# Expert layers: four-byte operand halves become scaled float16 halves

## The chip, the cores and the metric

One core of a Trainium2 chip runs the whole program. The metric is the device time of one execution in microseconds, the median over runs. The profile names the engines PE (TensorE matmul), PEld (its weight loads), DVE (VectorE), ACT (ScalarE), POOL (GpSimd) and SP (SyncE, which here issues DMAs).

## What is computed

Two layers of attention and feed-forward over 8192 tokens of 256 numbers; the last part is a mixture of 8 experts, of which every token uses 2. The part that matters here is the two products of the experts:

```python
T = Bb * Ss                                    # 8192 tokens here
cap = int(K * CAP_FACTOR * ((T + E - 1) // E)) # 2048 places for each of E = 8 experts
...
h = jax.nn.relu(jnp.einsum('ecd,edh->ech', disp, w1) + b1[:, None, :])   # d = 256, h = 1024
out = jnp.einsum('ech,ehd->ecd', h, w2) + b2[:, None, :]
gathered = out[idx_k, loc_c]
y = jnp.einsum('tk,tkd->td', gates_k * valid, gathered)
```

## The kernel before

The program runs four stages one after another: `layers_phase`, `attend_phase`, `experts_phase`, `combine_phase`. The change lies in the third and, for the first two experts, at the end of the second.

**How an expert is tiled.** An expert's 2048 places are four chunks of 512 tokens. A turn is two experts (`u` = 0 and 1), so eight chunks; there are four turns, of which the first and last are written out and the middle two are one loop. The expert's weights `w1` and `w2` (each 2048 columns of float32 a partition) are loaded into buffer `u` and split: the high half is a rounded copy that ScalarE writes in a four-byte matmul format (`split_weights`, L2004), the low half is the difference, which VectorE subtracts (L2053). A product of two split operands is three matmuls: high x high, high x low, low x high (`product`, L1949).

**One chunk on each engine.** TensorE (`turn`, L1957) runs the first layer: for each of eight blocks `m` of the middle layer two times three matmuls of 512 columns into one of four PSUM banks `hb`. Then it transposes the next chunk's tokens into `tb` (L1946), and runs the second layer: for each of four tiles `t` of 128 tokens eight times three matmuls of 256 columns into one of two banks `ob` (L1984 to L1986). During the first tile it waits before block `m` for `hl` of that block (L1981), and before tile `t` for the output copy of tile `t - 2` (L1977).

ScalarE (L2010) writes `hh`, the rounded ReLU of each block, from `hb` with the bias `b1now`; then `xh`, the rounded half of the next chunk's tokens; in the third chunk of a turn (`c == NCH - 2`) the high weight halves of the second expert, in the seventh those of the next turn's first.

VectorE (L2060) runs for each block `h` (bias and ReLU in full, L2074) after `hh`, and `hl = h - hh` (L2077). Then, in this order: `xl`, the low half of the next chunk's tokens (`split_tokens`, L2040); in the third and seventh chunk the naming of the tokens to gather (`name_tokens`, L2046) and both low weight halves (L2058); then the four output copies `og = ob + b2now` (L2091), each after its tile. Its work is in this written order, and one wait holds all that follows.

**The queues.** SP (L1872) issues the weight loads of the next turn when the low halves in that buffer are done, and the loads of the token table when the outputs of that expert are sent. GpSimd gathers tokens and sends outputs by indirect DMA, three chunks apart (L1920). The first two experts' weights and tables are loaded during the last group of attention (`FirstLoads.load_all`, L1241); at the end of attention VectorE names the first tokens (L1816) and then handles attention's last output (L1817).

## Time and profile before

| what | us |
|---|---|
| median of three runs | 3219.13 (3217.91 to 3226.62) |
| profiled execution, span from first to last instruction | 3214.5 |
| median of the runs less that span | 4.6 |
| PE busy over the span | 2893.3 (90%) |
| DVE busy over the span | 2555.0 (79%) |
| ACT busy over the span | 2044.4 (64%) |

The busy shares are means over four stages with different limits. Matmuls are pipelined, so the duration drawn for one is longer than the distance to the next; for the time of a row of matmuls the starts are to be read.

### The profile page before, as it was taken

How to read it: one execution, taken by the hardware profiler on the slowest of the kernel's cores; microseconds unless marked ns; L12 is line 12 of the kernel's file. 1: busy time of each engine (PE TensorE's matmuls, PEld its weight loads, DVE VectorE, ACT ScalarE, POOL GpSimd, SP SyncE). 2: the span in 40 equal slices, each digit the busy share in tenths (PEclk: the TensorE clock that was granted, in tenths of full speed). 3: DMA queues.
4: the chain of work that ended last, by engine and by line, in shares of the span. 5: the costliest groups of instructions: out<-in, count | busy, mean ns of one | idle time of the engine just before them, and what ended most of it. 6: DMA issues, size and time to landing. Idle time of an engine off the chain costs nothing. (4 is left out here: it accounts for less than half of the span.)

```text
span 3214.5 us, 66525 instructions
## 1 busy us (share of the span) xinstructions
PE 2893.3 (90%) x26519; PEld 1757.1 (55%) x26520; DVE 2555.0 (79%) x3560; ACT 2044.4 (64%) x3430; POOL 674.3 (21%) x1035
## 2 busy tenths in 40 slices
PE   5888888872899999999999999999899999999987
PEld 3555555550334443344344434434388888888975
DVE  4888888877899999999999999999265665666567
ACT  2555555540699999999999999999732232333234
POOL 1333333341222322000000000000132343332300
PEclk9999999985899999999999999999999999999999
DMA  2223333325223112222220122202121222212349
GB/s 76 69 86 89 88 91 93 93 86 102 51 55 54 36 24 54 54 54 53 54 53 17 43 54 54 53 22 87 52 68 34 71 80 73 68 42 70 103 150 309
DMA packets 252583, 230.21 MB, mean 72 GB/s; under 512 B 60908, under 2 KB 234988, under 8 KB 252012
## 3 DMA queue, kind: packets, MB, share of 16 engines
q1 hardware_dynamic: 235896, 192.32, 22.9%
q0 software_dynamic: 16384, 33.64, 3.3%
q8 instruction: 215, 3.52, 0.5%
q14 instruction: 88, 0.72, 0.1%
HBM read 124.21 MB, written 101.06 MB: 70 GB/s over the span
## 5 line engine op out<-in xcount | busy, mean ns | idle before, releaser
L1746 ACT ACTIVATE at_ex<-at_so,keep_exp_scale 128x512 f32<-128x512 f32 (+1 forms) x2304 | 1336.3, 679 | 203.6 <-PE at_so L1582 115.8
L1784 DVE TENSOR_REDUCE at_best<-at_p 128x2 f32<-128x1024 f32 (+3 forms) x1280 | 1284.5, 1060 | 111.1 <-PE at_p L1602 80.9
L1621 PE MATMUL at_so<-at_qs,at_ks 50*128 50x512 f16 (+3 forms) x2560 | 734.3, 352 | 33.0 <-ACT at_ex L1746 32.6
L1602 PE MATMUL at_p<-at_ks,at_qs 48*128 48x512 f16 (+3 forms) x2560 | 681.4, 358 | 50.6 <-DVE at_best L1784 49.4
L1692 PE MATMUL at_so<-at_ex,at_vs 128*32 128x256 f32 (+2 forms) x8704 | 697.2, 392 | 0.0
L2020 ACT ACTIVATE e_hh<-e_hb,e_b1now 128x512 fp32r<-128x512 f32 x256 | 176.4, 689 | 519.0 <-PE e_hb L1954 504.6
L1621 PEld LDWEIGHTS at_so<-at_qs,at_ks 50*128 50x128 f16 x2560 | 208.2, 93 | 517.6 <-ACT at_ex L1746 339.4
L1257 POOL DMA_INDIRECT e_xg<-s_xn,e_token x128 | 143.4, 1121 | 1359.5 <-DVE e_token L1252 1235.0
L1984 PE MATMUL e_ob<-e_w2h,e_hh 128*128 128x256 f32 x1024 | 295.3, 288 | 15.1 <-DVE e_og L2091 15.1
L1986 PE MATMUL e_ob<-e_w2h,e_hl 128*128 128x256 f32 x1024 | 291.8, 285 | 0.0
L1985 PE MATMUL e_ob<-e_w2l,e_hh 128*128 128x256 f32 x1024 | 291.7, 285 | 0.0
L1692 PEld LDWEIGHTS at_so<-at_ex,at_vs 128*32 128x32 f32 x8704 | 171.5, 108 | 195.5 <-issue 139.2
L1602 PEld LDWEIGHTS at_p<-at_ks,at_qs 48*128 48x128 f16 x2560 | 204.4, 93 | 103.7 <-DVE at_best L1784 94.6
L2074 DVE TENSOR_SCALAR e_h<-e_hb,e_b1now 128x512 f32<-128x512 f32 x256 | 190.9, 746 | 56.3 <-ACT e_hh L2020 50.2
L2091 DVE TENSOR_TENSOR e_og<-e_ob,e_b2now 128x256 f32<-128x256 f32 x128 | 53.7, 424 | 227.8 <-PE e_ob L1986 227.4
L1984 PEld LDWEIGHTS e_ob<-e_w2h,e_hh 128*128 128x128 f32 x1024 | 198.5, 194 | 16.9 <-DVE e_og L2091 16.5
L1952 PE MATMUL e_hb<-e_xh,e_w1h 128*128 128x512 f32 x512 | 200.7, 392 | 6.8 <-DVE e_xl L2043 3.7
L1953 PE MATMUL e_hb<-e_xl,e_w1h 128*128 128x512 f32 x512 | 200.3, 391 | 0.0
L1954 PE MATMUL e_hb<-e_xh,e_w1l 128*128 128x512 f32 x512 | 200.1, 391 | 0.0
L1985 PEld LDWEIGHTS e_ob<-e_w2l,e_hh 128*128 128x128 f32 x1024 | 198.7, 194 | 0.0
L1986 PEld LDWEIGHTS e_ob<-e_w2h,e_hl 128*128 128x128 f32 x1024 | 198.5, 194 | 0.0
L2077 DVE TENSOR_TENSOR e_hl<-e_h,e_hh 128x512 fp32r<-128x512 f32 x256 | 177.2, 692 | 8.8
(267 smaller groups left out, 4498.6 us busy)
## 6 DMA issues: line engine op xcount, KB each, us to landing
s_v<-a_v SPq DMA_DIRECT2D x64, 256.0 KB, 3.0
s_qk<-a_part SPq DMA_DIRECT2D x128, 128.0 KB, 2.4
at_vs<-s_v SPq DMA_DIRECT2D x32, 512.0 KB, 10.3
s_eo<-at_empty SPq DMA_DIRECT2D x16, 1024.0 KB, 7.6
e_w<-w SPq DMA_DIRECT2D x16, 1024.0 KB, 7.7
f_rows<-s_eo SPq DMA_DIRECT2D x32, 512.0 KB, 8.0
at_qs<-s_qk SPq DMA_DIRECT2D x96, 128.0 KB, 4.4
at_ks<-s_qk SPq DMA_DIRECT2D x96, 128.0 KB, 7.2
```

Of the source, the lines that this page charges most:

```text
L1602: last = pe.matmul(out, qs[rows, buf, p, qt * P:(qt + 1) * P], ks[rows, buf, p, ch * SEG:ch * SEG + w], start=True, stop=ch != qc)
L1621: last = pe.matmul(so[:, v % NST, at:at + w], ks[rows, r, p, kt * P:(kt + 1) * P], qs[rows, r, p, q0:q0 + w], start=True, stop=not diag)
L1692: last = pe.matmul(ob[h * HW:(h + 1) * HW, q0:q0 + w], vs[:, r, kt, h * HW:(h + 1) * HW], ex[:, (G * x + h) % NE, at:at + w], start=(kt == ...
L1746: ev.done(act.activation(ex[:, v % NE, 0:width], so[:, v % NST, 0:width], ACT.Exp, scale=keep["exp_scale"][:, 0:1]), "ex")
L1784: last = dve.tensor_reduce(best[:, row:row + PAIRS * TT + 1:PAIRS * TT, ch], p1[:, at % NP1, :, to:to + w], AX, ALU.max)
L1952: pe.matmul(out, ah, bh, start=(j == 0), stop=False)
L1953: pe.matmul(out, ah, bl, start=False, stop=False)
L1954: last = pe.matmul(out, al, bh, start=False, stop=(j == len(pairs) - 1))
L1984: pe.matmul(out, high, w2h[:, u, m, :], start=(m == 0), stop=False)
L1985: pe.matmul(out, high, w2l[:, u, m, :], start=False, stop=False)
L1986: last = pe.matmul(out, low, w2h[:, u, m, :], start=False, stop=(m == HC - 1))
L2074: ev.done(dve.tensor_scalar(h[:, m % 2], hb[:, m % NH, :], b1now[:, u, m:m + 1], 0.0, ALU.add, ALU.max), "hraw")
```

## The change

Tokens, weights and the middle layer are held as two float16 parts in place of two four-byte parts. Since float16 has a narrow exponent range, each is multiplied by a power of two before it is split: tokens by a constant, each expert's weights and middle layer by powers found from the largest magnitudes of `w1`, `b1` and `w2`. `first_sizes` and `second_sizes` take the maxima on VectorE, `spread_sizes` brings them to all partitions by two DMAs through DRAM (the second waits for the first), and `find_scales` works out the powers in eleven steps on VectorE, each waiting for the one before. Subtractions become multiply and subtract, `hh` gets a scale beside its bias, and the output copy a scale beside its addition. The maxima and scales of the next turn's experts stand between `split_tokens` and the output copies of chosen chunks; those of the first two experts stand ahead of attention's last output. SP's loop is written in another order, with the spreading in it.

```diff
+TOKEN_LIFT = 2.0 ** 10
...
+        self.sev = Events(nc, ctx, "es", dict(stat=3, sent=1, spread=1, scale=11), {"sent", "spread"},
+                          {"stat", "sent", "spread", "scale"})
...
+    def first_sizes(self, dve, e, u):
+        self.sev.done(dve.tensor_reduce(self.stat[:, u, 0:1], self.w1[:, u].rearrange("p k h -> p (k h)"), AX, ALU.max,
+                                        apply_absolute_value=True), "stat")
+
+    def second_sizes(self, dve, e, u):
+        self.sev.done(dve.tensor_reduce(self.stat[:, u, 1:2], self.b1[:, bass.ds(e, 1)].rearrange("p o h -> p (o h)"), AX, ALU.max,
+                                        apply_absolute_value=True), "stat")
+        self.sev.done(dve.tensor_reduce(self.stat[:, u, 2:3], self.w2[:, u].rearrange("p k d -> p (k d)"), AX, ALU.max,
+                                        apply_absolute_value=True), "stat")
+
+    def spread_sizes(self, sp, e, u):
+        self.sev.wait(sp, "stat", e, 3)
+        self.sev.done(sp.dma_start(self.dram["sizes"][u].rearrange("(p k) -> p k", k=3), self.stat[:, u]), "sent")
+        self.sev.wait(sp, "sent", e, 1)
+        self.sev.done(sp.dma_start(self.spread[:, u], self.dram["sizes"][u].partition_broadcast(P)), "spread")
+
+    def find_scales(self, dve, e, u):
+
+        done = [0]
+
+        def then(ins):
+            done[0] += 1
+            self.sev.done(ins, "scale")
+            self.sev.wait(dve, "scale", e, done[0])
+
+        widest, power, fall = self.widest[:, u], self.power[:, u], self.fall[:, u]
+        up, down = self.up[:, u].bitcast(F32), self.down[:, u].bitcast(F32)
+        b1 = self.b1[:, bass.ds(e, 1)].rearrange("p o h -> p (o h)")
+        self.sev.wait(dve, "spread", e, 1)
+        then(dve.tensor_reduce(widest, self.spread[:, u].rearrange("p (q k) -> p k q", k=3), AX, ALU.max))
+        then(dve.scalar_tensor_tensor(out=self.widest[:, u, 1:2], in0=self.widest[:, u, 0:1], scalar=float(D), in1=self.widest[:, u, 1:2],
+                                      op0=ALU.mult, op1=ALU.add))
+        then(dve.tensor_scalar(power, widest.bitcast(I32), 23, None, ALU.arith_shift_right))
+        then(dve.tensor_scalar(fall, power, 64.0, -14.0, ALU.max, ALU.add))
+        then(dve.tensor_scalar(power, fall, -1.0, 254.0, ALU.mult, ALU.add))
+        then(dve.tensor_scalar(self.down[:, u], fall, float(1 << 23), None, ALU.mult))
+        then(dve.tensor_scalar(self.up[:, u], power, float(1 << 23), None, ALU.mult))
+        then(dve.tensor_scalar(self.b1sum[:, u], b1, up[:, 0:1], TOKEN_LIFT, ALU.mult, ALU.mult))
+        then(dve.tensor_scalar(self.b1act[:, u], b1, up[:, 1:2], None, ALU.mult))
+        then(dve.tensor_scalar(self.shrink[:, u:u + 1], down[:, 0:1], up[:, 1:2], 1.0 / TOKEN_LIFT, ALU.mult, ALU.mult))
+        then(dve.tensor_scalar(self.restore[:, u:u + 1], down[:, 1:2], down[:, 2:3], None, ALU.mult))
...
+                for u in range(2):
+                    soon.spread_sizes(sp, u, u)
...
+                dve.wait_ge(soon.consts, 48)
+                for u in range(2):
+                    dve.wait_ge(soon.pev.sem[f"w{u}"], 32)
+                    soon.first_sizes(dve, u, u)
+                    soon.second_sizes(dve, u, u)
+                for u in range(2):
+                    soon.find_scales(dve, u, u)
...
-        w1h = sb("w1h", [P, 2, DC, HID], F32R)
-        w2h = sb("w2h", [P, 2, HC, D], F32R)
-        w1l = sb("w1l", [P, 2, DC, HID], F32R)
-        w2l = sb("w2l", [P, 2, HC, D], F32R)
-        xh = sb("xh", [P, DC, SEG], F32R)
-        xl = sb("xl", [P, DC, SEG], F32R)
+        w1h = sb("w1h", [P, 2, DC, HID], F16)
+        w2h = sb("w2h", [P, 2, HC, D], F16)
+        w1l = sb("w1l", [P, 2, DC, HID], F16)
+        w2l = sb("w2l", [P, 2, HC, D], F16)
+        xh = sb("xh", [P, DC, SEG], F16)
+        xl = sb("xl", [P, DC, SEG], F16)
...
-        hh = sb("hh", [P, HC, SEG], F32R)
-        hl = sb("hl", [P, HC, SEG], F32R)
+        hh = sb("hh", [P, HC, SEG], F16)
+        hl = sb("hl", [P, HC, SEG], F16)
...
-                def turn(i):
-                    for u in range(2):
-                        xev.wait(sp, "wl", 2 * i + u, 2)
-                        sp.sem_inc(passed, 1)
-                        soon.load_weights(sp, i + 1, u)
-                    for u in range(2):
-                        for k in range(2):
-                            pev.wait(sp, f"out{k}", i * (TURN // 2) + (u + 1) * NCH // 2, 0)
-                        sp.sem_inc(passed, 1)
-                        soon.load_table(sp, i + 1, u)
-
-                with sp.Fori(0, NTURN - 1) as i:
-                    turn(i)
+                def next_weights(i, u):
+                    xev.wait(sp, "wl", 2 * i + u, 2)
+                    sp.sem_inc(passed, 1)
+                    soon.load_weights(sp, i + 1, u)
+
+                def next_table(i, u):
+                    for k in range(2):
+                        pev.wait(sp, f"out{k}", i * (TURN // 2) + (u + 1) * NCH // 2, 0)
+                    sp.sem_inc(passed, 1)
+                    soon.load_table(sp, i + 1, u)
+
+                def turn(i, first):
+                    next_weights(i, 0)
+                    if not first:
+                        next_table(i - 1, 1)
+                    next_weights(i, 1)
+                    soon.spread_sizes(sp, 2 * i + 2, 0)
+                    next_table(i, 0)
+                    soon.spread_sizes(sp, 2 * i + 3, 1)
+
+                turn(0, True)
+                with sp.Fori(1, NTURN - 1) as i:
+                    turn(i, False)
+                next_table(NTURN - 2, 1)
...
-                        ev.done(act.activation(xh[:, k, :], tb[:, k, :], ACT.Copy), "xh")
+                        ev.done(act.activation(xh[:, k, :], tb[:, k, :], ACT.Copy, scale=TOKEN_LIFT), "xh")
...
+                    soon.sev.wait(act, "scale", 2 * i + u, 11)
                     for j, (dst, src) in enumerate(((w1h, w1), (w2h, w2))):
                         if not which or j in which:
-                            xev.done(act.activation(dst[:, u], src[:, u], ACT.Copy), "wh")
+                            scale = soon.up[:, u, 2 * j:2 * j + 1].bitcast(F32)
+                            xev.done(act.activation(dst[:, u], src[:, u], ACT.Copy, scale=scale), "wh")
...
-                        if c % NCH == 0:
-                            xev.wait(act, "now", 2 * i + u, 2)
                         for m in range(HC):
                             ev.wait(act, "h", n, m + 1)
                             if m == 0:
                                 ev.wait(act, "o", n, 0)
-                            ev.done(act.activation(hh[:, m, :], hb[:, m % NH, :], ACT.Relu, bias=b1now[:, u, m:m + 1]), "hh")
+                            ev.done(act.activation(hh[:, m, :], hb[:, m % NH, :], ACT.Relu, bias=soon.b1act[:, u, m:m + 1],
+                                                   scale=soon.shrink[:, u:u + 1]), "hh")
...
-                        ev.done(dve.tensor_tensor(xl[:, k, :], tb[:, k, :], xh[:, k, :].bitcast(F32), ALU.subtract), "xl")
+                        ev.done(dve.scalar_tensor_tensor(out=xl[:, k, :], in0=tb[:, k, :], scalar=TOKEN_LIFT, in1=xh[:, k, :],
+                                                         op0=ALU.mult, op1=ALU.subtract), "xl")
...
-                        xev.done(dve.tensor_tensor(low[:, u], w[:, u], high[:, u].bitcast(F32), ALU.subtract), "wl")
+                        scale = soon.up[:, u, 2 * j:2 * j + 1].bitcast(F32)
+                        xev.done(dve.scalar_tensor_tensor(out=low[:, u].rearrange("p k n -> p (k n)"), in0=w[:, u].rearrange("p k n -> p (k n)"),
+                                                          scalar=scale, in1=high[:, u].rearrange("p k n -> p (k n)"),
+                                                          op0=ALU.mult, op1=ALU.subtract), "wl")
...
-                            xev.done(dve.tensor_copy(b1now[:, u:u + 1], b1[:, at(i, u)]), "now")
                             xev.done(dve.tensor_copy(b2now[:, u:u + 1], b2[:, at(i, u)]), "now")
-                            xev.wait(dve, "now", 2 * i + u, 2)
+                            xev.wait(dve, "now", 2 * i + u, 1)
                         for m in range(HC):
                             ev.wait(dve, "hh", n, m + 1)
                             ev.wait(dve, "hl", n, max(m - 1, 0))
-                            ev.done(dve.tensor_scalar(h[:, m % 2], hb[:, m % NH, :], b1now[:, u, m:m + 1], 0.0,
+                            ev.done(dve.tensor_scalar(h[:, m % 2], hb[:, m % NH, :], soon.b1sum[:, u, m:m + 1], 0.0,
                                                       ALU.add, ALU.max), "hraw")
                             ev.wait(dve, "hraw", n, m + 1)
-                            ev.done(dve.tensor_tensor(hl[:, m, :], h[:, m % 2], hh[:, m, :].bitcast(F32),
-                                                      ALU.subtract), "hl")
+                            ev.done(dve.scalar_tensor_tensor(out=hl[:, m, :], in0=h[:, m % 2], scalar=soon.shrink[:, u:u + 1],
+                                                             in1=hh[:, m, :], op0=ALU.mult, op1=ALU.subtract), "hl")
                         if c < TURN - 1 or more:
                             split_tokens(n + 1)
+                        if c == 1 and not first:
+                            soon.find_scales(dve, 2 * i + 1, 1)
                         if c == NCH - 2:
                             name_tokens(i, 1)
                             split_weights(i, 1)
+                        if c == 3 and more:
+                            pev.wait(dve, "w0", i + 1, 2)
+                            soon.first_sizes(dve, 2 * i + 2, 0)
+                        if c == 4 and more:
+                            soon.second_sizes(dve, 2 * i + 2, 0)
+                        if c == 5 and more:
+                            soon.find_scales(dve, 2 * i + 2, 0)
+                            pev.wait(dve, "w1", i + 1, 2)
+                            soon.first_sizes(dve, 2 * i + 3, 1)
                         if c == TURN - 2 and more:
                             name_tokens(i + 1, 0)
                             split_weights(i + 1, 0)
+                        if c == TURN - 1 and more:
+                            soon.second_sizes(dve, 2 * i + 3, 1)
                         for t in range(TT):
                             ev.wait(dve, "o", n, t + 1)
                             if t == 0 and (c >= 2 or not first):
                                 pev.wait(dve, f"out{c % 2}", i * (TURN // 2) + c // 2, 0)
-                            ev.done(dve.tensor_tensor(og[:, c % 2, t, :], ob[:, t % 2, 0:D], b2now[:, u], ALU.add), "oc")
+                            ev.done(dve.scalar_tensor_tensor(out=og[:, c % 2, t, :], in0=ob[:, t % 2, 0:D], scalar=soon.restore[:, u:u + 1],
+                                                             in1=b2now[:, u], op0=ALU.mult, op1=ALU.add), "oc")
```

## Rows read from the trace of the kernel before

**Rows 1.** Stretches, busy us: length, PE, PEld, DVE, ACT, POOL; then PEclk, DMA share, GB/s.
```profile
2277.60:2309.00 31.40, 30.59 (x313) 10.42 (x306) 0.00 (x0) 29.93 (x53) 7.61 (x8) 0.97 0.14 39
2314.30:3092.00 777.70, 755.83 (x4864) 690.48 (x4864) 479.71 (x742) 240.01 (x336) 262.67 (x247) 0.99 0.21 68
```

**Rows 2.** Timeline of TensorE, one plain chunk: start us, duration us, engine, line, operation.
```profile
2831.63 0.40 PE L1952 MATMUL e_hb<-e_xh,e_w1h 128*128 128x512 f32 x1
...
2842.54 1.04 PE L1946 MATMUL e_tb<-e_ident,e_xg 128*128 128x128 f32 x8
2843.34 0.36 PE L1984 MATMUL e_ob<-e_w2h,e_hh 128*128 128x256 f32 x1
...
2854.93 0.40 PE L1952 MATMUL e_hb<-e_xh,e_w1h 128*128 128x512 f32 x1
```

**Rows 3.** Timeline of VectorE in the same chunk.
```profile
2834.11 0.75 DVE L2074 TENSOR_SCALAR e_h<-e_hb,e_b1now 128x512 f32<-128x512 f32 x1 [1.85 <-ACT e_hh L2020]
...
2835.51 0.75 DVE L2074 TENSOR_SCALAR e_h<-e_hb,e_b1now 128x512 f32<-128x512 f32 x1
...
2844.62 0.69 DVE L2077 TENSOR_TENSOR e_hl<-e_h,e_hh 128x512 fp32r<-128x512 f32 x1
2845.23 1.28 DVE L2043 TENSOR_TENSOR e_xl<-e_tb,e_xh 128x512 fp32r<-128x512 f32 x2
2846.49 0.42 DVE L2091 TENSOR_TENSOR e_og<-e_ob,e_b2now 128x256 f32<-128x256 f32 x1
```

**Rows 4.** Timeline of VectorE, then TensorE, around a split's wait; idle time before in brackets.
```profile
2480.32 0.17 DVE L1252 TENSOR_SCALAR e_token<-e_table 128x16 int32<-128x16 int32 x1
...
2485.01 0.75 DVE L2091 TENSOR_TENSOR e_og<-e_ob,e_b2now 128x256 f32<-128x256 f32 x2
...
2483.03 0.28 PE L1986 MATMUL e_ob<-e_w2h,e_hl 128*128 128x256 f32 x1
2485.48 0.39 PE L1984 MATMUL e_ob<-e_w2h,e_hh 128*128 128x256 f32 x1 [2.17 <-DVE e_og L2091]
```

**Rows 5.** Waits of the expert stage: who for whom, us in total, times, longest.
```profile
PE e_ob L1984 <- DVE e_og L2091: 15.1, 7, 2.2
```

**Rows 6.** Stretches as in 1, right after two split waits; PEclk is the granted clock.
```profile
2388.90:2391.90 3.00, 3.00 (x16) 3.00 (x16) 0.00 (x0) 0.00 (x0) 2.17 (x3) 0.50 0.82 261
2485.60:2489.00 3.40, 3.40 (x29) 3.40 (x30) 0.50 (x2) 0.00 (x0) 2.49 (x4) 1.00 0.29 82
```

**Rows 7.** Timeline of TensorE: starts of the third chunk and the next, third turn.
```profile
2757.81 0.40 PE L1952 MATMUL e_hb<-e_xh,e_w1h 128*128 128x512 f32 x1
...
2785.03 0.40 PE L1952 MATMUL e_hb<-e_xh,e_w1h 128*128 128x512 f32 x1
```

**Rows 8.** Timeline of TensorE, first stage: products with two-byte operands.
```profile
309.07 1.47 PE L515 MATMUL a_pb<-a_wf_piece,a_xq 128*128 128x256 bf16 x12
```

**Rows 9.** Groups by line and shape, VectorE and ScalarE: busy us, mean ns, idle before.
```profile
L1784 DVE TENSOR_REDUCE at_best<-at_p 128x2 f32<-128x1024 f32 x896 | 1048.7, 1220 | 85.2 <-PE at_p L1602 80.9
...
L924 DVE SCALAR_TENSOR_TENSOR a_z<-a_pb,a_in_scale,a_fbias 128x512 f32<-128x512 f32 x32 | 24.0, 751 | 13.4 <-PE a_pb L515 12.7
...
L939 DVE SCALAR_TENSOR_TENSOR a_ez<-a_sc,a_z 128x512 f32<-128x512 f32 x32 | 22.1, 692 | 23.0 <-PE a_sc L530 21.8
...
L2058 DVE TENSOR_TENSOR e_w1l<-e_w,e_w1h 128x2048 fp32r<-128x2048 f32 x8 | 18.3, 2293 | 6.6 <-ACT e_w1h L2008 6.2
...
L643 ACT ACTIVATE a_xn<-a_x,a_offset,a_rstd 128x256 f32<-128x256 f32 x128 | 66.3, 591 | 10.3 <-POOL a_offset L344 10.3
...
L2194 ACT ACTIVATE f_second<-f_rows,keep_gate 128x256 f32<-128x256 f32 x64 | 27.2, 499 | 25.1 <-DMA f_rows<-s_eo 25.1
```

**Rows 10.** Timeline of VectorE, first stage: two dependent small steps.
```profile
79.80 0.17 DVE L858 TENSOR_SCALAR a_veps<-a_mv 128x4 f32<-128x4 f32 x1
80.00 0.17 DVE L861 TENSOR_SCALAR a_seed<-a_veps 128x4 int32<-128x4 int32 x1
```

**Rows 11.** One line's instructions: minimum, median, maximum ns, first and last start.
```profile
L933 DVE SCALAR_TENSOR_TENSOR a_z<-a_ez,a_z x16: 1225/2821/2822, 71.2 to 683.3; 128x1024 f32<-128x1024 f32 x16
```

More of the change, by code:

```diff
@@ L63 @@
 LIFT = 2.0 ** 15
+TOKEN_LIFT = 2.0 ** 10
+HC = HID // P
 RSQRT_MAGIC = 0x5F3759DF
@@ L1215, in sb @@
             return ctx.enter_context(nc.sbuf_tensor("e_" + name, shape, dt))
-        HC = HID // P
         self.ident = sb("ident", [P, P])
@@ L1225, in __init__ @@
         self.xg = sb("xg", [P, 2, TT, D])
+        self.stat = sb("stat", [P, 2, 3])
+        self.spread = sb("spread", [P, 2, P * 3])
+        self.widest = sb("widest", [P, 2, 3])
+        self.power = sb("power", [P, 2, 3], I32)
+        self.up = sb("up", [P, 2, 3], I32)
+        self.fall = sb("fall", [P, 2, 3], I32)
+        self.down = sb("down", [P, 2, 3], I32)
+        self.b1sum = sb("b1sum", [P, 2, HC])
+        self.b1act = sb("b1act", [P, 2, HC])
+        self.shrink = sb("shrink", [P, 2])
+        self.restore = sb("restore", [P, 2])
+        self.sev = Events(nc, ctx, "es", dict(stat=3, sent=1, spread=1, scale=11), {"sent", "spread"},
+                          {"stat", "sent", "spread", "scale"})
         self.pev = Events(nc, ctx, "ew", dict(w0=2, w1=2, t0=1, t1=1, g0=TT, g1=TT, out0=TT, out1=TT),
                           {"w0", "w1", "t0", "t1", "g0", "g1", "out0", "out1"}, {"g0", "g1", "out0", "out1"})
-        self.xev = Events(nc, ctx, "ex", dict(now=2, wh=2, wl=2, named=1), set())
+        self.xev = Events(nc, ctx, "ex", dict(now=1, wh=2, wl=2, named=1), set())
         self.consts = ctx.enter_context(nc.semaphore("e_consts"))
@@ L1828, in ps @@
             return ctx.enter_context(nc.psum_tensor("e_" + name, shape, dt))
-        HC = HID // P
         NCH = CAP // SEG
@@ L1834, in experts_phase @@
         table, token, xg = soon.table, soon.token, soon.xg
-        w1h = sb("w1h", [P, 2, DC, HID], F32R)
-        w2h = sb("w2h", [P, 2, HC, D], F32R)
-        w1l = sb("w1l", [P, 2, DC, HID], F32R)
-        w2l = sb("w2l", [P, 2, HC, D], F32R)
-        xh = sb("xh", [P, DC, SEG], F32R)
-        xl = sb("xl", [P, DC, SEG], F32R)
+        w1h = sb("w1h", [P, 2, DC, HID], F16)
[4 more added lines that the diff above has]
+        xl = sb("xl", [P, DC, SEG], F16)
         h = sb("h", [P, 2, SEG])
-        hh = sb("hh", [P, HC, SEG], F32R)
-        hl = sb("hl", [P, HC, SEG], F32R)
+        hh = sb("hh", [P, HC, SEG], F16)
+        hl = sb("hl", [P, HC, SEG], F16)
         og = sb("og", [P, 2, TT, D])
         b2now = sb("b2now", [P, 2, D])
-        b1now = sb("b1now", [P, 2, HC])
         tb = ps("tb", [P, DC, SEG])
@@ L2289 @@
     ("v", (NGROUPS, M, G * HW), F32), ("logits", (P, NT, E), F32), ("table", (NSLOT + TOPK * T, 1), I32),
-    ("y", (T, D), F32), ("eo", (2 * NSLOT, D), F32),
+    ("y", (T, D), F32), ("eo", (2 * NSLOT, D), F32), ("sizes", (2, P * 3), F32),
 ]
```

## The prediction

> **What bounds the kernel now.** I read the busy times by stage first. The change lies in the expert stage, 777.7 us of the 3214.5 us span, in which TensorE is busy for 755.8 us and VectorE for 479.7 us [rows 1]. So TensorE sets this stage, and what matters is when it starts a matmul, not how long one is drawn. I therefore read the timeline of TensorE over one chunk of 512 tokens in which nothing is split (the sixth of the third turn). Its first layer (48 matmuls of 512 columns) takes 2842.54 - 2831.63 = 10.91 us, or 0.227 us each; the eight transposes 0.80; the second layer (96 matmuls of 256 columns) 2854.93 - 2843.34 = 11.59, or 0.120 us each, the first 0.08 longer; the chunk 23.30 us [rows 2]. 32 such chunks are 745.6 us. Next comes VectorE in the same chunk: its first `h` starts 2.48 us after the chunk, the next one 1.40 later, the last `hl` starts at 2844.62 and ends 0.69 later, 13.68 us into the chunk; two `xl` and the first output copy follow, the copy at 14.86 [rows 3]. TensorE wants the last `hl` before matmul 22 of the second layer, at 10.91 + 0.80 + 0.08 + 21 x 0.12 = 14.31. VectorE is therefore only 0.6 us ahead in each chunk.
>
> The rest of the stage is waits. In the third and seventh chunk of a turn VectorE subtracts two weight halves before it copies outputs. There it names tokens at 2480.32, copies at 2485.01, and TensorE stands between 2483.03 and 2485.48 for want of an output bank [rows 4]: 2.45 less one interval plus a slower first matmul, 2.43 us. It happens 7 times, and nothing else on VectorE holds TensorE for long [rows 5]. After some of these waits the granted clock falls to 0.50 (1.2 GHz): from 2388.9 to 2391.9 only 16 matmuls ran, where 29 ran in 3.4 us at 1.00 (2.4 GHz) after another such wait [rows 6]. A chunk with the lower clock takes 2785.03 - 2757.81 = 27.22 us [rows 7], without it 23.30 + 2.43 = 25.73: the clock costs 1.5. Three of the seven waits show it, those of the third chunk in the first three turns. Chunks, waits and clock make 745.6 + 17.0 + 4.5 = 767.1 us; the 10.6 us that are left of the stage are its start, with a first chunk partly at the lower clock, and TensorE's loop branches. The change touches neither, and I keep them.
>
> **The matmuls.** Formats change, counts do not. The float16 operands are not in this stage's trace; the nearest row has two-byte operands, a 128x128 weight and 256 columns: twelve in 1.47 us, of which the last is 0.27, so (1.47 - 0.27) / 11 = 0.109 us apart [rows 8]. I take 0.109 for 256 columns and, as 256 columns more cost 0.227 - 0.120 = 0.107 [rows 2], 0.216 for 512. Ends: 0.120 and 0.227 (no gain), and 0.107 and 0.214, the columns alone. By themselves these would save 48 x 0.011 + 96 x 0.011 = 1.6 us a chunk, 50 us in all.
>
> **VectorE ahead of the second layer.** Most of that gain does not arrive. `hl` becomes a multiply and subtract with a scalar per partition. Such an instruction of 128x512 takes 751 ns where the one with a constant takes 692 [rows 9]; today's `hl` is 0.69 [rows 3]. Ends: 0 and +59 ns. I take +50, as the output is narrower. The pace of one `h` and one `hl` was (10.51 - 0.79) / 7 = 1.389 us (first `h` to last `hl` start, less one `h` with its hand-over) [rows 3] and becomes 1.439. ScalarE's `hh` gets a scale per partition beside its bias: 591 ns with two such operands against 499 with one [rows 9], +0.09; the first product is ready 6 x 0.011 = 0.065 sooner. So the first `h` starts at 2.50 and the last `hl` ends at 2.50 + 7 x 1.439 + 0.79 + 0.74 = 14.10 us. TensorE is there at 10.36 + 0.80 + 0.08 + 21 x 0.109 = 13.53 and waits 0.6. From 14.15 on, 75 matmuls of 0.109 remain: the chunk ends at 22.35, I say 22.4. 32 chunks: 716.8 us, 28.8 less than before, not 50.
>
> **VectorE behind it.** Between the last `xl` and the first output copy more work is queued, and TensorE waits for that copy before its third output tile. Without extras VectorE is free at 15.2 and the copy (with a scalar, 0.48) is done at 15.76; TensorE wants it at 14.15 + 0.33 + 24 x 0.109 = 17.10. So the cover is 1.34 us; the same reckoning for before gives 2.25, and the work of 4.7 then costs the 2.4 seen. What is longer than 1.34 stalls TensorE. Pieces: a subtract of 2048 columns takes 2.29 us, 2.21 to the next start; with a scalar 2.26. A maximum over 1024 columns takes 1.22 [rows 9], over 2048 then 2.2. A small dependent step starts 0.20 after the one before [rows 10], with a scalar per partition some 0.26; `find_scales` is one maximum over 384 (0.6), six small steps and four with scalars: 0.6 + 1.2 + 1.05 = 2.85. It waits for each of its own results and everything later on VectorE is queued behind. By chunk of a turn, work and stall: second `find_scales` 2.85, 1.5 (not in the first turn); third and seventh name and split, 0.2 + 2 x 2.26 = 4.7, 3.4 each; fourth 2.2, 0.9; fifth 2.34, 1.0; sixth 2.85 + 2.2 = 5.05, 3.7; eighth 2.34, 1.0. The last turn has only the second and third chunk's. Sum: 13.4 + 2 x 14.9 + 4.9 = 48.1 us, against 17.0 before.
>
> **The clock.** Ten of these stalls are 3.4 to 3.7 us, longer than any of the seven of before, of which three brought 1.2 GHz. I count nine of ten at 1.5: 13.5. Ends: three of ten (4.5) and ten (15).
>
> **What I cost at nothing.** The first two experts' maxima and scales go before attention's last output on VectorE: 2 x (4.6 + 2.85) = 14.9 us, with two chained DMAs between. VectorE is idle there for 31.4 us [rows 1], which covers it; without the cover it would be 15 us. SP's queue has only that last output behind the new transfers. In later turns SP waits for an expert's maxima, then for one small DMA, then issues the spread; behind these stand the table and weight loads. The scales are used a chunk later (some 20 us), and weights loaded at the start of a turn are first read in its fourth chunk. The gathers start from the naming, which comes some 0.5 us later in its chunk. ScalarE's longer splits end before VectorE wants them. The bias copy that goes stood in idle time.
>
> **Sum.** 716.8 + 48.1 + 13.5 + 10.6 = 789.0 against 777.7: +11.3 us. The profiled span is 3214.5, 4.6 below the median of the runs, 3219.1; the difference is added to the median: 3230.4 us.
>
> **Rivals.**
> (a) Not slower: the scalar operand lengthens `hl` by nothing, in every one of the 256 steps in which VectorE leads TensorE. Each ns there is 0.256 us, so 50 ns are 12.8 us: 3217.6. The point at which it decides is +5 ns, where the kernel is as fast as before. For it speaks that a narrower output may shorten the write; the 751 ns row speaks against.
> (b) The clock falls after three of ten stalls, as before: 9 us less, 3221.4. Together with (a): 3208.6, faster.
> (c) The change does not do what it says: float16 matmuls are issued no faster than the present ones. Then 75 x 0.011 = 0.8 us a chunk return, 26 us, of which some 6 come back as cover: 3251. The two-byte row speaks against.
> (d) `hl` and the weight splits run at less than half rate. The same kind of instruction, two float32 operands in SBUF, took 1225 ns at best and 2821 at the median in the first stage [rows 11], where GpSimd computes beside it; in the expert stage GpSimd only issues DMAs. At 2.3 times, `hl` adds 0.9 us to each of 256 steps and the splits 6 us an expert: 230 + 48, some 3500 us.
> The Trainium skill (Vector Engine (DVE) Microarchitecture Reference, section 7, Points that are easy to get wrong) says that such an instruction with two SBUF sources that aren't bf16 runs at half throughput; by this rule `hl` would gain 0.53 us and the kernel be near 3400. The row's best of 1225 ns for 1024 columns, the rate of other instructions, disagrees.
> (e) A wait takes the place of work: the two chained DMAs arrive after VectorE asks. It decides from some 15 us of delay in a chunk; 5 us more in each of six uses would be 30 us: 3261.
>
> **How the numbers follow.** Forecast 0.53, (a) 0.13, (b) 0.19, (a) with (b) 0.08, (c) 0.02, (d) 0.03, (e) 0.02. The measurement tells about 0.3% (9.7 us) from no change. The forecast's own range, 3222 to 3240 with the stalls uncertain by 0.4 us each, lies partly inside that, about 0.09 of its 0.53. Faster: (a) with (b) and a little of (a), 0.09. Same: 0.12 + 0.19 + 0.09 = 0.40. Slower: the rest, 0.51. The range takes in (a), (b), and the longer stalls, and leaves out (a) with (b) at its low end and (c) to (e): 3211 to 3248.
>
> **What would show it.** Second-layer matmuls 0.109 us apart; plain chunks of 22.4 us with a wait of 0.6 before the 22nd matmul of the second layer; `hl` 0.74 us long; `find_scales` near 2.85; stalls of 0.9 to 3.7 ahead of the third output tile in six or seven chunks of a full turn; a granted clock of 0.50 after most of the long ones; the end of attention unmoved. The prediction is wrong if plain chunks are near 22.0 or over 23, if stalls are absent, or if VectorE waits for the spread.

## The result and the profile after

The changed kernel takes 3234.08 us (median of six runs, 3231.18 to 3239.72), the kernel before 3220.47 in the same measurement (six runs, 3217.91 to 3226.62): a ratio of 1.0043 with a 95% interval from 1.0032 to 1.0055. It is slower by 13.6 us; the forecast was 11.3 more, and 3230.4 us.

The profiled execution of the changed kernel spans 3237.1 us, 22.6 more than the one of before. Of these, 3.4 us arise in attention, where only the scale work of the first two experts is new, and 1.3 in the last stage, where the code is the same; the experts take 17.9 more. The medians are only 13.6 apart, since the two profiled executions lie on either side of theirs: the changed kernel's took 3238.87 us, 4.8 above its median, and the one of before some 4 below, if its time exceeds its span of 3214.5 by the 1.8 us of the changed kernel's. The stretches of the changed kernel, the last 31.6 us of VectorE's idle time before the experts and the expert stage, with the columns of [rows 1]:

```profile
2281.10:2312.70 31.60, 30.77 (x314) 10.56 (x306) 14.27 (x30) 30.04 (x53) 7.63 (x8) 0.99 0.29 52
2317.67:3113.28 795.61, 727.01 (x4864) 485.76 (x4864) 540.34 (x818) 264.27 (x336) 267.71 (x247) 0.97 0.22 67
```

In the stage, TensorE is busy 28.8 us less for the same 4864 matmuls (755.83 before), and VectorE 60.6 us more (479.71 before), with 76 more instructions. The stage is longer all the same, so TensorE's waits grew by more than its work shrank. In the first stretch VectorE now works 14.27 us in what was idle time.

**A plain chunk**, the sixth of the last turn. TensorE's timeline, which answers to [rows 2]:

```profile
3046.66 0.38 PE L2026 MATMUL e_hb<-e_xh,e_w1h 128*128 128x512 f16 x1
3046.88 0.38 PE L2027 MATMUL e_hb<-e_xl,e_w1h 128*128 128x512 f16 x1
...
3057.02 1.04 PE L2020 MATMUL e_tb<-e_ident,e_xg 128*128 128x128 f32 x8
3057.89 0.27 PE L2058 MATMUL e_ob<-e_w2h,e_hh 128*128 128x256 f16 x1
3058.00 0.27 PE L2059 MATMUL e_ob<-e_w2l,e_hh 128*128 128x256 f16 x1
...
3060.70 0.28 PE L2058 MATMUL e_ob<-e_w2h,e_hh 128*128 128x256 f16 x1 [0.35 <-DVE e_hl L2155]
...
3068.90 0.38 PE L2026 MATMUL e_hb<-e_xh,e_w1h 128*128 128x512 f16 x1
```

and VectorE's in the same chunk, which answers to [rows 3]:

```profile
3048.97 0.75 DVE L2152 TENSOR_SCALAR e_h<-e_hb,e_b1sum 128x512 f32<-128x512 f32 x1 [1.62 <-ACT e_hh L2094]
3049.75 0.75 DVE L2155 SCALAR_TENSOR_TENSOR e_hl<-e_h,e_shrink,e_hh 128x512 f16<-128x512 f32 x1
3050.42 0.75 DVE L2152 TENSOR_SCALAR e_h<-e_hb,e_b1sum 128x512 f32<-128x512 f32 x1
...
3059.89 0.75 DVE L2155 SCALAR_TENSOR_TENSOR e_hl<-e_h,e_shrink,e_hh 128x512 f16<-128x512 f32 x1
3060.57 1.28 DVE L2118 SCALAR_TENSOR_TENSOR e_xl<-e_tb,e_xh 128x512 f16<-128x512 f32 x2
3061.76 0.47 DVE L2182 SCALAR_TENSOR_TENSOR e_og<-e_ob,e_restore,e_b2now 128x256 f32<-128x256 f32 x1
```

The first layer takes 3057.02 - 3046.66 = 10.36 us (10.91 before), 0.216 for each of 48 matmuls; two second-layer matmuls start 0.11 apart (0.12 before). Then TensorE stands before the 22nd matmul of the second layer: VectorE's last `hl` starts at 3059.89 and ends at 3060.64, and the matmul starts at 3060.70. VectorE's pace for one `h` and one `hl` is 3050.42 - 3048.97 = 1.45 us (1.39 before). The chunk takes 3068.90 - 3046.66 = 22.24 us, in the loop some 0.1 more; before it took 23.30.

**A chunk with extra work**, the sixth of the second turn, on VectorE's timeline:

```profile
2661.34 0.66 DVE L1294 TENSOR_REDUCE e_widest<-e_spread 128x3 f32<-128x384 f32 x1
2662.03 0.16 DVE L1295 SCALAR_TENSOR_TENSOR e_widest<-e_widest 128x1 f32<-128x1 f32 x1
...
2664.02 0.21 DVE L1305 TENSOR_SCALAR e_restore<-e_down 128x1 f32<-128x1 f32 x1
2664.27 2.29 DVE L1266 TENSOR_REDUCE e_stat<-e_w 128x1 f32<-128x2048 f32 x1
2666.48 0.87 DVE L2182 SCALAR_TENSOR_TENSOR e_og<-e_ob,e_restore,e_b2now 128x256 f32<-128x256 f32 x2
```

and on TensorE's, the end of the second output tile and the start of the third:

```profile
2663.13 0.27 PE L2060 MATMUL e_ob<-e_w2h,e_hl 128*128 128x256 f16 x1
2667.01 0.28 PE L2058 MATMUL e_ob<-e_w2h,e_hh 128*128 128x256 f16 x1 [3.61 <-DVE e_og L2182]
```

The eleven steps of `find_scales` run from 2661.34 to the next instruction at 2664.27, 2.93 us; the maximum takes it to 2666.48; only then does the first output copy run, and TensorE, which had issued its last matmul at 2663.13, goes on at 2667.01. Right behind it the granted clock is low (columns of [rows 6]):

```profile
2668.00:2670.50 2.50, 2.50 (x14) 1.79 (x12) 0.00 (x0) 0.00 (x0) 0.00 (x0) 0.50 0.00 0
```

The waits of the whole stage (who for whom, us in total, times, longest) answer to [rows 5]:

```profile
PE e_ob L2058 <- DVE e_og L2182: 43.5, 22, 3.6
PE e_ob L2058 <- DVE e_hl L2155: 14.8, 31, 0.9
PE e_hb L2026 <- issue: 6.2, 2, 3.3
```

The waits for output copies grew from 15.1 us in 7 places to 43.5 in 22. The wait for `hl` is new, 14.8 us in total and in nearly every chunk. The third row is TensorE at the two starts of the loop's turns: 3.1 us before (1.53 and 1.55), 6.2 now.

### The profile page after: what moved, and what is told of

Read it like the earlier page. It is cut to its first block and busy times, and to the rows that moved or that the text cites. A ratio compares the mean times of both kernels' runs of the same rounds, so it can differ in the third digit from the quotient of the medians.

```text
span 3237.1 us, 66699 instructions
## 1 busy us (share of the span) xinstructions
PE 2862.3 (88%) x26519; PEld 1551.1 (48%) x26520; DVE 2630.0 (81%) x3664; ACT 2070.0 (64%) x3430; POOL 680.6 (21%) x1035
## 5 line engine op out<-in xcount | busy, mean ns | idle before, releaser
L2094 ACT ACTIVATE e_hh<-e_hb,e_b1act,e_shrink 128x512 f16<-128x512 f32 x256 | 199.2, 778 | 515.6 <-PE e_hb L2028 515.6
L2058 PE MATMUL e_ob<-e_w2h,e_hh 128*128 128x256 f16 x1024 | 288.4, 282 | 58.5 <-DVE e_og L2182 43.5
L2059 PE MATMUL e_ob<-e_w2l,e_hh 128*128 128x256 f16 x1024 | 287.8, 281 | 0.0
L2060 PE MATMUL e_ob<-e_w2h,e_hl 128*128 128x256 f16 x1024 | 287.6, 281 | 0.0
L2152 DVE TENSOR_SCALAR e_h<-e_hb,e_b1sum 128x512 f32<-128x512 f32 x256 | 190.9, 746 | 55.6 <-ACT e_hh L2094 49.5
L2026 PE MATMUL e_hb<-e_xh,e_w1h 128*128 128x512 f16 x512 | 195.4, 382 | 10.1 <-issue 6.2
L2155 DVE SCALAR_TENSOR_TENSOR e_hl<-e_h,e_shrink,e_hh 128x512 f16<-128x512 f32 x256 | 192.5, 752 | 9.0
L2027 PE MATMUL e_hb<-e_xl,e_w1h 128*128 128x512 f16 x512 | 195.3, 381 | 0.0
L2028 PE MATMUL e_hb<-e_xh,e_w1l 128*128 128x512 f16 x512 | 195.1, 381 | 0.0
L1640 PE MATMUL at_so<-at_identb,at_query_mask 64*128 64x64 bf16 x2048 | 178.2, 190 | 0.6 <-issue 0.6
## 6 DMA issues: line engine op xcount, KB each, us to landing
at_vs<-s_v SPq DMA_DIRECT2D x32, 512.0 KB, 10.6
```

The costliest lines, as they stand in the source:

```text
L1640: return pe.matmul(out[:, half * HALF:(half + 1) * HALF], mask[rows, half, :], identb[rows, rows], start=False, stop=last)
L2026: pe.matmul(out, ah, bh, start=(j == 0), stop=False)
L2027: pe.matmul(out, ah, bl, start=False, stop=False)
L2058: pe.matmul(out, high, w2h[:, u, m, :], start=(m == 0), stop=False)
L2059: pe.matmul(out, high, w2l[:, u, m, :], start=False, stop=False)
L2060: last = pe.matmul(out, low, w2h[:, u, m, :], start=False, stop=(m == HC - 1))
```

## The experiments

My theory after the result: the format itself saves time, and three things give it back: the scalar operand in `hl`, which makes VectorE late at the 22nd matmul of each chunk; the scale work queued ahead of the output copies; and the low clock behind the long waits. The rivals: the format is worth little; the clock or TensorE's loop starts are what costs; or the extra work costs by its amount, wherever it stands. The kernel before took 3219.2 and 3219.62 us in the two groups of runs; ratios are to these.

**The format alone.** Into the kernel before:

```diff
-        hl = sb("hl", [P, HC, SEG], F32R)
+        hl = sb("hl", [P, HC, SEG], F16)
...
-                            ev.done(dve.tensor_tensor(hl[:, m, :], h[:, m % 2], hh[:, m, :].bitcast(F32),
+                            ev.done(dve.tensor_tensor(hl[:, m, :], h[:, m % 2], hh[:, m, :],
```

and so for the other seven tiles of halves.

> The kernel before with its operand halves in float16 and nothing else: no scales, no maxima, subtractions as they were (small values lose digits). Theory (the gain of the format is cut by VectorE's lead): plain chunks of 21.9 to 22.0 us with a wait of some 0.2 before the 22nd matmul of the second layer, in place of 23.30; seven split waits of 3.2 to 3.3 us in place of 2.43, each with the clock at 1.2 GHz after it; about 3190 us, 30 less than before. Rival (the matmuls set the time): chunks of 21.7, split waits as before, 50 less, 3170.

Measured: 3180.02 us, ratio 0.9872 [0.9856, 0.9889], between the two expectations. Plain chunks take 21.71 to 21.84 us and have no wait before the 22nd matmul, so in them the rival was right and the theory wrong: without the scalars, TensorE's own pace sets their time. That is some 1.5 us in each of 32, or 48. TensorE's waits in the stage:

```profile
PE e_ob L1984 <- DVE e_og L2091: 20.2, 7, 2.9
```

The seven waits of TensorE behind a weight split (split waits from here on) grew from 15.1 us [rows 5] to 20.2, because TensorE now arrives sooner, and the clock fell behind five of them in place of three. So the format is worth 39 us, of 48 in plain chunks. The changed kernel stands 54 us above this one: that is the price of the scaling.

**The scalar in `hl`.** Into the changed kernel:

```diff
-                            ev.done(dve.scalar_tensor_tensor(out=hl[:, m, :], in0=h[:, m % 2], scalar=soon.shrink[:, u:u + 1],
+                            ev.done(dve.scalar_tensor_tensor(out=hl[:, m, :], in0=h[:, m % 2], scalar=2.0 ** -30,
```

> The changed kernel with a constant in place of the scalar per partition in hl (the middle layer's low half is wrong by this, its work is not). Theory: hl takes 692 ns in place of 752, the wait before the 22nd matmul shrinks by 8 x 0.06 = 0.48 us, a plain chunk from 22.3 to 21.85, the kernel by 15 us to 3219. Rival (the wait there has another cause, ScalarE's longer hh or the hand-over): the wait and the time stay, 3234.

Measured: 3219.86 us, ratio 1.0001 [0.9991, 1.0011], 14.2 us under the changed kernel, as the theory had it. The group of `hl` by line and shape (busy us, mean ns, idle before), first in this kernel:

```profile
L2155 DVE SCALAR_TENSOR_TENSOR e_hl<-e_h,e_hh 128x512 f16<-128x512 f32 x256 | 177.1, 692 | 8.7
```

and in the changed kernel:

```profile
L2155 DVE SCALAR_TENSOR_TENSOR e_hl<-e_h,e_shrink,e_hh 128x512 f16<-128x512 f32 x256 | 192.5, 752 | 9.0
```

A scalar that is read per partition costs 60 ns, a constant none, with the same number of columns, formats and places. Plain chunks fall to 21.75 to 21.83 us, and the wait for `hl` from 14.8 us to this:

```profile
PE e_ob L2058 <- DVE e_hl L2155: 2.0, 3, 0.9
```

32 chunks that are 0.55 us shorter would make 17.6, where the medians show 14.2. What makes up the difference isn't shown: the clock fell behind six of the ten long waits in this profile, and the runs lie 13.5 us apart (3212.81 to 3226.28).

**The scale work in the turns.** The maxima, `find_scales` and the spreads inside the turns are taken out:

```diff
-                        if c == 1 and not first:
-                            soon.find_scales(dve, 2 * i + 1, 1)
...
-                        if c == 5 and more:
-                            soon.find_scales(dve, 2 * i + 2, 0)
...
-                    soon.sev.wait(act, "scale", 2 * i + u, 11)
+                    soon.sev.wait(act, "scale", u, 11)
```

> The changed kernel without the maxima and scales inside the turns: experts 2 to 7 are scaled as experts 0 and 1 (SP's spreading goes with them, so the weight load also leaves the loop branch). Theory: the waits at the third output tile go in the second, fourth, fifth, sixth and eighth chunks (24.5 us by the profile) and with them the low clock after the sixth (7) and the slower branches (4.5): 36 us less, 3198. Rival (this work only fills time that TensorE spends otherwise waiting): under 10 less.

Measured: 3199.42 us, ratio 0.9939 [0.9923, 0.9956]: 34.7 us under the changed kernel, as expected. The waits of its stage:

```profile
PE e_ob L2056 <- DVE e_og L2167: 21.5, 7, 3.1
PE e_ob L2056 <- DVE e_hl L2153: 15.0, 32, 0.9
```

Only the seven split waits are left, and the wait for `hl` is as before. The clock fell behind one of the seven, though each is as long (3.34 us from matmul to matmul) as in the changed kernel, where it fell behind all. The profiled execution took 3194.71 us, 4.7 under the median, so its count of one need not be that of every run.

The two parts, 14.2 and 34.7, make 48.9 of the 54 us by which scaling burdens the format.

**The clock by itself.** While TensorE waits at the third output tile, it multiplies into a bank of `hb` that is free then; the sums are thrown away.

```diff
+                            if t == 2 and (c == 2 or (more and c in (5, 6))):
+                                for _ in range(34 if c == 5 else 29):
+                                    pe.matmul(hb[:, 0, 0:D], hh[:, 0, 0:P], w2h[:, u, 0, :], start=True, stop=True)
```

> The changed kernel with matmuls of no use (29, 34 and 29 of 256 columns, into a free bank) that TensorE runs while it waits for the third output tile in the third, sixth and seventh chunks. Theory (the low clock follows TensorE's idle time and its price is real): the granted clock stays at 1.00 in these ten chunks, each ends 1.5 to 2.7 us sooner, 19 us in all, 3215; the waits for VectorE themselves stay. Rival (the recorded clock does not set the time there, VectorE does): no change, 3234.

Measured: 3218.09 us, ratio 0.9992 [0.9983, 1.0002], 16.0 us under the changed kernel with more work, where 19 had been expected. TensorE's timeline and the stretch right behind it, in the sixth chunk of the third turn:

```profile
2855.93 3.87 PE L2053 MATMUL e_hb<-e_w2h,e_hh 128*128 128x256 f16 x34
```

```profile
2862.00:2864.90 2.90, 2.90 (x29) 2.61 (x27) 0.48 (x1) 0.00 (x0) 0.00 (x0) 1.00 0.00 0
```

The waits are as long as ever, but the clock stays at 2.4 GHz behind all ten: 29 matmuls in 2.90 us, where the changed kernel's row above has 14 in 2.50. Chunk by chunk the ten are 1.4 to 2.7 us shorter than the changed kernel's, 18.3 us together. Behind both starts of the loop's turns the clock fell in this kernel, behind one in the changed one, which takes some of that back. So the clock's price is shown, not argued.

**The same work in another place.** The splits and scale work stand behind the first and second output copy, with nothing left out:

```diff
-                        if c == NCH - 2:
-                            name_tokens(i, 1)
-                            split_weights(i, 1)
...
                             ev.done(dve.scalar_tensor_tensor(out=og[:, c % 2, t, :], in0=ob[:, t % 2, 0:D], scalar=soon.restore[:, u:u + 1],
                                                              in1=b2now[:, u], op0=ALU.mult, op1=ALU.add), "oc")
+                            if t == 0:
+                                if c == 1 and not first:
+                                    soon.find_scales(dve, 2 * i + 1, 1)
+                                if c == NCH - 2:
+                                    split_weights(i, 1, 0)
...
+                            if t == 1:
+                                if c == NCH - 2:
+                                    split_weights(i, 1, 1)
```

> The changed kernel with all the extra work of VectorE (weight halves, maxima, scales) behind the first or second output copy of its chunk, where VectorE otherwise waits for TensorE, in place of ahead of the first. Theory (place, not amount, costs the time): the waits at the third tile (47 us) and the low clock after them (19) go, nothing comes instead, since a copy may be 2.6 us late before TensorE wants its bank: 66 us less, 3168. Rival (VectorE has no room there and the work comes out as later waits, at the fourth tile or at the next chunk's first layer): no more than half of that, 3200.

Measured: 3171.27 us, ratio 0.9852 [0.9835, 0.9868]: 62.8 us under the changed kernel and 1.5% under the one of before. VectorE in a third chunk, where both halves are split:

```profile
2383.15 0.48 DVE L2167 SCALAR_TENSOR_TENSOR e_og<-e_ob,e_restore,e_b2now 128x256 f32<-128x256 f32 x1
2383.54 2.34 DVE L2135 SCALAR_TENSOR_TENSOR e_w1l<-e_w,e_up,e_w1h 128x2048 f16<-128x2048 f32 x1
2385.80 0.48 DVE L2167 SCALAR_TENSOR_TENSOR e_og<-e_ob,e_restore,e_b2now 128x256 f32<-128x256 f32 x1
2386.20 2.34 DVE L2135 SCALAR_TENSOR_TENSOR e_w2l<-e_w,e_up,e_w2h 128x2048 f16<-128x2048 f32 x1
2388.45 0.48 DVE L2167 SCALAR_TENSOR_TENSOR e_og<-e_ob,e_restore,e_b2now 128x256 f32<-128x256 f32 x1
```

and TensorE's waits in its stage:

```profile
PE e_ob L2058 <- DVE e_hl L2155: 16.4, 33, 0.9
PE e_hb L2026 <- issue: 5.4, 2, 2.8
```

Each piece of 2.3 us now fits between two copies, which are wanted about 2.6 us apart. The row for output copies is gone, all chunks but those at the start of the stage and of the loop's turns take 22.2 to 22.4 us, and the clock falls behind none of these, only behind one start of the loop's turns. The work costs by its place, not by its amount.

**The same in the kernel before.** To compare the two formats without split waits, the kernel before got its splits in the same places:

```diff
                             ev.done(dve.tensor_tensor(og[:, c % 2, t, :], ob[:, t % 2, 0:D], b2now[:, u], ALU.add), "oc")
+                            if t < 2 and c == NCH - 2:
+                                split_weights(i, 1, t)
+                            if t < 2 and c == TURN - 2 and more:
+                                split_weights(i + 1, 0, t)
```

> The kernel before with its weight subtractions behind the first and second output copy. Theory: its seven waits of 2.43 us and the three falls of the clock go, 21 us less, 3198; the distance from this kernel to the changed one with the work moved (3168) is then what float16 gives where no work is in the way: 30 us, about 1 us a chunk. Rival: the moved work comes out elsewhere, 3219.

Measured: 3196.04 us, ratio 0.9927 [0.9911, 0.9944], with plain chunks of 23.30 us throughout. The two kernels without split waits are 24.8 us apart, where 30 had been expected: the plain chunks give (23.30 - 22.35) x 32 = 30, and some 5 us of it go at the loop's starts. The chunks that end there exceed a plain one by 2.2 and 1.7 us here and by 2.8 and 3.0 in the changed kernel's version, and the chunks behind them by 0.1 and 0.4 here and by 1.4 and 2.1 there, the first of these two at the low clock.

**TensorE's loop starts.** The changed kernel holds SP's table wait behind the first weight load, so that at the turn of the loop other transfers run than before. To see whether that lengthens the starts of the turns:

```diff
-                    next_weights(i, 0)
                     if not first:
                         next_table(i - 1, 1)
+                    next_weights(i, 0)
                     next_weights(i, 1)
```

> The changed kernel with SP waiting for the table of the second expert before it loads the next weights of the first, so that the 2 MB load starts after TensorE's loop branch and not just before it. Theory (the branch has to fetch instructions through the DMA engines and the weight load is in its way): TensorE's idle time at the two branches falls from 3.3 and 2.9 us to the 1.5 of before, and the low clock after the second goes: 4 to 5 us less, 3230. Rival (the branch waits for something else, such as VectorE's later end of the turn): 3.3 and 2.9 stay.

Measured: 3231.68 us, ratio 1.0037 [1.0023, 1.0051], about what was expected, but not for the reason given. The first start exceeds a plain chunk by 3.4 us as in the changed kernel (3.5); the second by 2.5 in place of 3.15. The order of the queue explains at most a small part of these starts. The low clock behind the second start is gone, as the theory had it (the chunk there takes 22.34 us in place of 23.66). In this profile the clock also fell behind nine of the ten long waits and not ten, at 1.5 to 1.7 us each and never 2.6, with the same waits.

Over all kernels here the excess lay between 1.7 and 4.1 us. The DMA packets in the traces narrow the search. At both starts in all ten profiles, the first matmul of the new turn starts 1.7 to 2.2 us after a packet of 16 KB has landed on queue q8, whose kind the profile gives as instruction, however long the start takes. Before, that packet landed within 0.1 us of the start of the old turn's last matmul; in the changed kernel it landed 1.8 and 1.4 us after it, and the packet ahead of it took 2.3 to 2.7 us in place of 0.9 to 1.0. So TensorE seems to stand there for its next instructions. What makes them late isn't shown: transfers of data ran between the two matmuls in the changed kernel (some 0.9 MB) and none before, but the run above took most of them away and its first start stayed as long.

**The last wait.** With the work behind the copies, only the wait for `hl` is left. Here the products with `hh` of the first two output tiles all go first, and those with `hl` after them (together with the order of the run before):

```diff
+                        for t in range(2):
+                            for m in range(HC):
+                                if t == 0:
+                                    ev.wait(pe, "hh", n, m + 1)
+                                highs(t, m)
+                        for t in range(2):
+                            for m in range(HC):
+                                if t == 0:
+                                    ev.wait(pe, "hl", n, m + 1)
+                                last = low(t, m)
+                            ev.done(last, "o")
```

> The changed kernel with the work moved behind the copies, SP's table wait ahead of the weight load, and the second layer's order changed: for the first two output tiles TensorE runs all products with hh first and those with hl after them. Theory (the wait before the 22nd matmul is VectorE's lead alone): hl is wanted 39 matmuls into the second layer, some 15.5 us into the chunk, when it has been done since 14.1; the wait goes, plain chunks fall from 22.35 to 21.75, 18 us less than with the work moved alone, near 3148. Rival: the first copy, which now comes later, holds the third tile instead, and chunks stay above 22.

Measured: 3160.0 us, ratio 0.9817 [0.9801, 0.9833], the best version here, 12 us short of what was expected. TensorE's waits in its stage:

```profile
PE e_hb L2026 <- issue: 7.9, 2, 4.0
...
PE e_ob L2052 <- DVE e_og L2181: 3.1, 6, 0.6
```

The row for `hl` is gone, and plain chunks take 21.71 us, 0.6 less than in the version with the work behind the copies: 20 us over 32. Of these, 2.5 go at the loop's starts (4.1 us over a plain chunk each), and 4.2 in the six chunks with `find_scales`, 0.6 to 0.8 longer each: the first output copy comes later after this order, and what is queued behind it ends later. That leaves 13.3; the profiled executions are 12.8 apart and the medians 11.3.

## Why the prediction was right or wrong

The terms of its sum beside the profile of the changed kernel:

| term | forecast, us | measured, us |
|---|---|---|
| 32 plain chunks | 716.8 | 715.2 |
| waits ahead of the third output tile | 48.1 | 47.0 |
| low clock | 13.5 | 19.6 |
| start of the stage and loop starts | 10.6 | 13.8 |
| stage | 789.0 | 795.6 |

The clock is the 18.3 us of the ten chunks against the version with filled waits, and 1.3 behind one loop start; the waits are TensorE's gaps less one interval; the plain chunks are what is left, 22.35 us each.

**The matmuls** were right: 0.216 and 0.109 us apart, from the row with two-byte operands [rows 8]. Rival (c), no faster, fell.

**VectorE ahead of the second layer** was right: `hl` takes 752 ns (+50 forecast, +60 measured against 692), `hh` 778 against 689 (+0.09 forecast), the wait before the 22nd matmul 0.5 to 0.7 us, the plain chunk 22.24 to 22.42. Rival (a), a scalar that costs nothing, fell; its price, given as 12.8 us, is 14.2 in the run with a constant.

**VectorE behind it** was right but for one term: the second chunk's wait was put at 1.5 us and measured 1.87 in the loop (1.58 in the last turn). The others, forecast and measured: third and seventh chunk 3.4 and 3.23, fourth 0.9 and 0.82, fifth and eighth 1.0 and 0.89, sixth 3.7 and 3.77. `find_scales`, put at 2.85, took 2.93.

**The clock** was mis-sized for the profiled execution. "I count nine of ten at 1.5" was the step: it fell behind all ten, cost 1.4 to 1.7 us at eight of them, and behind two of the sixth chunk's waits it stayed low for longer and cost 2.6 to 2.7 each. In the run with the other queue order, with the same waits, it was nine of ten at 1.5 to 1.7, which is what had been forecast; so the size of this miss may differ from execution to execution. The row of 1.5 came from waits of 2.45 us [rows 4]; nothing in the trace of before had a wait as long as these. Rival (b), three of ten, fell. But that all long waits bring it isn't so either: one of seven in the version without the scale work, with the same 3.34 us.

**The loop starts** were wrong: "The change touches neither, and I keep them" of the 10.6 us. They exceed a plain chunk by 3.5 and 3.15 us now, by 1.7 each before. Of all steps this is the one with no working behind it. The longer starts go with a later landing of a packet of instructions; why it lands later, the runs don't settle.

**What was costed at nothing** held, but for the end of attention and, it may be, SP's new order, which puts other transfers at the loop's starts. VectorE's 14.27 us ahead of attention's last output lie in the stretch in which it was idle [rows 1]. Attention ended 3.4 us later in the profiled run, though its unchanged end had been forecast; that work is an unlikely reason, since it is over at 2300.06 and attention's last output comes at 2312.77. The first chunk of the stage, which follows, starts anywhere between 2316.73 and 2325.89 in the ten profiles, with the new work (2316.73 with the constant in `hl`) or without it (2324.37 with the format alone), so 3.4 us lie within that spread. No wait for the spread stands in any turn: rival (e) fell.

**Rival (d)**, half rate with two SBUF sources, fell: `hl` with 752 ns for 512 columns is at the rate of an `h` with one source (746), and a weight split of 2048 columns took 2345 ns, against 2293 as a plain subtract [rows 9]. The sentence of the Trainium skill (Vector Engine (DVE) Microarchitecture Reference, section 7, Points that are easy to get wrong) on half throughput for such sources doesn't hold for these instructions; the measurement decides.

**The sum** is 6.6 us short of the stage as profiled, nearly all of it clock and loop starts. The medians are only 2.3 us further apart than forecast (13.6 against 11.3). The mean granted clock of the six runs lies between 0.968, that of the profiled execution, and 0.970, so part of what the profile shows is not in every run. That the forecast time came within 4 us therefore says less than the table: two of its terms were too small there, and the plain chunks and the waits a little too large.

## What to carry to other kernels

A faster format is worth only as much as the engine that feeds TensorE can follow: here 48 us of matmul time shrank to 30, since one operand read per partition added 60 ns to each of 256 steps that stood right ahead of TensorE. Extra work on such an engine costs by its place in the queue: ahead of the output copy it cost the wait and the clock behind it, between two copies nothing, and moving it was worth 63 us where the format alone was worth 39. Cost the work that comes with a format (scales, maxima) as carefully as the format, and ask of every loop boundary whether what runs beside it has changed.

## What the runs showed of the hardware

A scalar read per partition costs VectorE 60 ns in a multiply and subtract of 128x512 (752 against 692), and ScalarE 91 ns when it stands beside a bias read per partition (778 against 687 with the format alone, which writes the same type). The granted clock isn't decided by the length of one wait: in one profiled execution each, it fell to 0.50 behind all ten waits of 3.34 to 3.88 us in the changed kernel, behind nine of the same ten with SP's other order, behind six of ten with the constant in `hl`, and behind one of seven of 3.34 without the scale work. With matmuls of no use in these waits it fell behind none of ten. TensorE's start of a turn in the loop costs 1.7 to 4.1 us over a plain chunk in kernels whose loop bodies differ little; the first matmul came 1.7 to 2.2 us after a packet of 16 KB on the instruction queue q8 had landed, in all twenty starts.
